# A feature-crossing tower on 8 cores: gathers that wait for tiles, layer 2's partial sums inside the loop, a GpSimd addition and another order of TensorE behind it

## The chip, the cores and the metric

One Trainium2 chip, 8 cores, each with TensorE (PE), VectorE (DVE), ScalarE (ACT), GpSimd (POOL) and SyncE (SP). Every core computes 128 of the 1024 samples by itself; no core waits for another. The metric is the device time of the slowest core, in us.

## The reference

39 embedding tables give a vector of 16 numbers each per sample (`x`, 39 x 16). Three layers follow, with h = 39, 128 and 128 rows of the layer before and 128 outputs each; then a small dense network of three layers.

```
e = stack([tbl_f[ids[:, f]] for f in range(39)], axis=1)     # (b, 39, 16)
prev = e
for k in range(3):
    z = einsum('bmd,bhd->bdmh', e, prev).reshape(b, 16, 39 * h)
    t = transpose(einsum('bdc,co->bdo', z, w[k]) + bias[k])   # (b, 128, 16)
    t = t / sqrt(sum(t * t over outputs and d))               # one norm per sample
    logit.append(t); prev = t
s = sum(concatenate(logit), axis=-1)                          # (b, 384): sums over d
h1 = relu(concatenate([s, dense_ctx]) @ W_top1 + b_top1)      # 512
h2 = relu(h1 @ W_top2 + b_top2)                               # 256
y = h2 @ W_top3                                               # 1
```

## The kernel before, in words

The program of each engine is written out by hand; semaphores order the engines. It has three stages.

**The head (layer 0).** 20 small tables are looked up on TensorE (one-hot matrices times table, line 835, six banks: `picked` counts them); VectorE masks and sums what was picked (lines 548 and 558, `x_ready`). The rows of the other 19 tables are gathered by indirect DMAs from GpSimd (line 304), 128 rows of 64 bytes each, numbered k = 0 to 18. The fields come in the order of `ORDER`, cut into chunks by `SIZE`; a chunk is either looked up (`NEAR`) or gathered (`FAR`, a semaphore `gathered` each). For chunk c VectorE forms the products of its fields with all fields up to its end (`products(c)`, line 570, `z_made`): pairs (m, h) with 16 numbers each, 838 pairs in all. These rows are cut into 7 blocks (`STARTS`, `ENDS`) of at most 128 pairs. `NEEDS` says how many chunks a block needs. Each block is worked in 4 tiles of 4 embedding positions (28 tiles, numbered n): TensorE turns a tile (`turn`, line 785, counted by `z_turned`), ScalarE copies it (line 416, `zf_ready`), TensorE contracts it with W0 (`contract`, lines 800 and 805 to 807, counted by `z_used`) three tiles behind the turn. In the last two blocks VectorE subtracts the high part (line 614, `zl_ready`). W0 is the sum of two loads (`fold_w0`, line 582); SP loads the first two blocks of it first, the rest behind (`w0_in`). Between its products and subtractions VectorE makes the low part of W1 in four pieces (`weight_low`, line 577).

**The loop (layers 1 and 2).** 32 units u = 0 to 31, 16 per layer, each for one d: TensorE makes 10 banks of 4 fields (lines 908 to 910, three matmuls a bank). Banks marked D are scaled and summed by VectorE (line 717, `d_item`); banks marked P are scaled by ScalarE (line 473) into `V`, and summed by GpSimd (line 321): `first_pair`, `second_pair`, `fifth_bank`, `both` (the two sums of pairs), `fold` and `finish`. VectorE merges both (lines 665, 671) and normalizes and adds the bias (line 685) into one of 8 slots of `TT` (`t_ready`). ScalarE squares it (line 438, `squared`). Every 4 units VectorE sums four slots into `SP` (`part_sum`, line 696); `sum_parts` (line 702) adds the parts.

**The tail.** The last unit's sums are added on TensorE into the bank `LASTB` by multiplication with the unit matrix: `sum_last_pair` for GpSimd's two pairs (line 938), two matmuls for VectorE's two sums (lines 960, 961). Then VectorE forms the last `TT` (line 751), ScalarE its squares, VectorE their sum (line 657), ScalarE the root (line 430), VectorE the reciprocal (line 758) and a diagonal matrix (line 765), with which TensorE turns and scales the last sum (`turn_sum`, line 890). `first_layer(f)` (lines 948, 950) is the part of the dense network's first layer that doesn't need layer 2; the rest (lines 969, 975, 981) follows the turn.

## Time and profile before

| | us |
|---|---|
| median of 3 runs (lowest to highest) | 288.72 (288.38 to 290.11) |
| the profiled execution | 288.93 |
| its span, slowest core | 286.8 |
| head, loop, tail on that core | 52.4, 221.3, 13.1 |

The profile shows one execution. The span runs from the first to the last instruction of a core; the profiled time is 2.1 us longer. Times in rows count from the core's first instruction. PE entries are modelled and overlap, so their sum may exceed the time passed. "Idle before <- X" names the work whose end released a waiting instruction.

### The profile page before, as it was taken

The page shows a single profiled execution, that of the slowest core. Times are in us where ns is not written, and L with a number is a line of the kernel's source. Part 1 is how long each engine was busy: PE and PEld are TensorE (multiplying, and loading weights), DVE is VectorE, ACT ScalarE, POOL GpSimd, SP SyncE. Part 2 cuts the span into 40 slices and gives each one's busy share as a digit, 9 for nine tenths or more (in the row PEclk, how much of TensorE's full clock was granted, in tenths as well). Part 3 has the DMA queues.
Part 4 walks back from the last instruction along what each step waited for, and adds up shares of the span by engine and source line. Part 5 has one row for each costly group of instructions (what it writes and reads, how often), then busy time and mean ns, then how long its engine had stood idle before and what let it go on. Part 6 is the DMA issues. An engine that isn't in the chain of part 4 may idle for free. (4 is left out here: it accounts for less than half of the span.)

```text
span 286.8 us, 5067 instructions; the slowest of 8 cores (283.6 to 286.8 us)
## 1 busy us (share of the span) xinstructions
PE 278.0 (97%) x1322; PEld 224.9 (78%) x1322; DVE 252.0 (88%) x807; ACT 228.3 (80%) x783; POOL 230.1 (80%) x214
## 2 busy tenths in 40 slices
PE   8598999999999999999999999999999999999996
PEld 8564668788788888878888888878888888888885
DVE  5698468896998999999999889999988898889882
ACT  3527845898996989898888888888998888888822
POOL 4688800389979899999999999889899999999920
PEclk9999999999999999999999999999999999999999
DMA  6946016500000000000400000000000000000000
GB/s 143 256 138 183 3 32 209 140 0 2 0 2 1 2 0 1 1 2 8 181 2 2 0 0 5 1 0 0 3 1 0 0 3 1 0 0 2 2 0 0
DMA packets 4562, 9.53 MB, mean 33 GB/s; under 512 B 1251, under 2 KB 2341, under 8 KB 4534
## 3 DMA queue, kind: packets, MB, share of 16 engines
q1 hardware_dynamic: 3782, 8.98, 11.0%
q0 software_dynamic: 608, 0.16, 0.6%
q8 instruction: 10, 0.16, 0.2%
q14 instruction: 18, 0.15, 0.2%
q10 hardware_dynamic: 144, 0.08, 0.1%
HBM read 9.22 MB, written 0.00 MB: 32 GB/s over the span
## 5 line engine op out<-in xcount | busy, mean ns | idle before, releaser
L321 POOL TENSOR_TENSOR ARENA<-ARENA 128x512 f32<-128x512 f32 x188 | 199.8, 1092 | 16.9 <-ACT ARENA L473 12.1
L473 ACT ACTIVATE ARENA<-bank,emb 128x128 f32<-128x128 f32 x636 | 179.6, 383 | 20.5 <-PE bank L910 17.8
L717 DVE SCALAR_TENSOR_TENSOR ARENA<-bank,emb,ARENA 128x128 f32<-128x128 f32 x518 | 149.6, 346 | 3.7 <-PE bank L910 1.6
L908 PE MATMUL bank<-WH,PH 128*128 128x512 f32 x320 | 125.8, 393 | 0.5 <-DVE ARENA L717 0.5
L910 PE MATMUL bank<-WH,PL 128*128 128x512 f32 x320 | 123.5, 386 | 0.0
L909 PE MATMUL bank<-WL,PH 128*128 128x512 f32 x320 | 122.8, 384 | 0.0
L908 PEld LDWEIGHTS bank<-WH,PH 128*128 128x128 f32 x320 | 60.1, 188 | 14.2 <-DVE ARENA L717 1.7
L910 PEld LDWEIGHTS bank<-WH,PL 128*128 128x128 f32 x320 | 60.0, 188 | 12.3
L909 PEld LDWEIGHTS bank<-WL,PH 128*128 128x128 f32 x320 | 60.2, 188 | 11.0
L304 POOL DMA_INDIRECT emb<-in_tbl,idx x19 | 26.4, 1387 | 9.2 <-issue 4.6
L717 DVE SCALAR_TENSOR_TENSOR ARENA<-bank,emb,ZERO 128x128 f32<-128x128 f32 x64 | 19.5, 348 | 8.9 <-PE bank L910 8.8
L785 PEld LDWEIGHTS bank<-eye,ARENA 128*120 128x120 f32 (+4 forms) x112 | 15.4, 182 | 10.5 <-issue 9.9
L800 PE MATMUL bank<-ARENA 120*128 120x512 f32 (+2 forms) x40 | 20.4, 602 | 1.2 <-issue 1.1
L570 DVE TENSOR_TENSOR ARENA<-emb 128x256 f32<-128x256 f32 (+9 forms) x10 | 15.5, 1554 | 6.2 <-DMA emb<-in_tbl,idx 6.1
L416 ACT COPY ARENA<-bank 120x512 f32<-120x512 f32 (+2 forms) x20 | 11.4, 597 | 11.0 <-PE bank L785 8.6
L314 POOL TENSOR_TENSOR ARENA<-ARENA 128x512 f32<-128x512 f32 x3 | 3.9, 1290 | 18.3 <-ACT ARENA L406 18.2
L785 PE MATMUL bank<-eye,ARENA 128*120 128x128 f32 (+4 forms) x112 | 16.0, 274 | 1.4 <-DVE ARENA L570 1.2
L438 ACT ACTIVATE ARENA<-ARENA 128x128 f32<-128x128 f32 x32 | 10.6, 331 | 5.4 <-DVE ARENA L685 4.2
L577 DVE TENSOR_TENSOR WL<-ARENA,WH 128x1248 fp32r<-128x1248 f32 x8 | 13.3, 1662 | 0.0
L685 DVE SCALAR_TENSOR_TENSOR ARENA<-bank,inv,BIAS 128x128 f32<-128x128 f32 x31 | 10.7, 346 | 0.2
L717 DVE SCALAR_TENSOR_TENSOR bank<-bank,emb,ARENA 128x128 f32<-128x128 f32 x30 | 10.6, 354 | 0.0
L393 ACT CAST WH<-ARENA 128x1248 fp32r<-128x1248 f32 x8 | 10.0, 1256 | 0.0
(104 smaller groups left out, 172.4 us busy)
## 6 DMA issues: line engine op xcount, KB each, us to landing
ARENA<-in_w SPq DMA_DIRECT2D x8, 624.0 KB, 4.6
ARENA<-in_near SPq DMA_DIRECT2D x4, 256.0 KB
ARENA<-in_wt SPq DMA_DIRECT2D x1, 768.0 KB
ARENA<-in_wt SPq DMA_DIRECT2D x1, 512.0 KB
ARENA<-in_near SPq DMA_DIRECT2D x1, 320.0 KB
ARENA<-in_w0a SPq DMA_DIRECT2D x1, 320.0 KB
ARENA<-in_w0b SPq DMA_DIRECT2D x1, 320.0 KB
emb<-in_tbl,idx POOLq DMA_INDIRECT x19
```

The lines of the kernel that those rows point to most:

```text
L304: nc.gpsimd.indirect_dma_start(out=emb[:, f * D:(f + 1) * D], out_offset=None, in_=tables[k], in_offset=bass.IndirectOffsetOnAxis(ap=idx[: ...
L321: return nc.gpsimd.tensor_tensor(dst, one, two, ALU.add)
L416: nc.scalar.copy(dst[0:r], TZ[n % NTZ][0:r, :]).then_inc(zf_ready, 1)
L473: ins = nc.scalar.activation(V[:, v % NV, O * i:O * i + O], U[place(g) % NRING][:, O * i:O * i + O], ACT.Copy, scale=X[:, m, u % D:u % D + 1])
L570: nc.vector.tensor_tensor(Z[:, r0:r1, :].rearrange("b (m h) d -> b m h d", m=s), X[:, 0:f + s, :].unsqueeze(1).to_broadcast([BC, s, f + s, ...
L577: nc.vector.tensor_tensor(WL[:, k, cut(q)], RAW[q], WHf[:, k, cut(q)], ALU.subtract).then_inc((w1l_ready, w2l_ready)[k], 1)
L717: nc.vector.scalar_tensor_tensor(dst, U[place(g) % NRING][:, O * i:O * i + O], X[:, m, u % D:u % D + 1], ZERO[:] if fresh else accD[:, u % ...
L785: ins = nc.tensor.transpose(TZ[n % NTZ][0:r, BC * e:BC * e + BC], Z[:, STARTS[i]:ENDS[i], TD * j + e], EYE)
L800: nc.tensor.matmul(T0[j][:], W0[0:r, i, :], ZF[0:r, n % NZF, :], start=(i == 0), stop=False).then_inc(z_used, 1)
L908: nc.tensor.matmul(dst, PH[:, k, d, :], WH[:, k, cols], start=True, stop=False)
L909: nc.tensor.matmul(dst, PH[:, k, d, :], WL[:, k, cols], start=False, stop=False)
L910: nc.tensor.matmul(dst, PL[:, k, d, :], WH[:, k, cols], start=False, stop=True).then_inc(u_ready, 1)
```

## The change

In the head: the order of fields moves the fourth gathered field behind all looked-up ones, where it is a chunk of its own (chunk 6, one field). Chunk 2 has three gathered fields. There are 835 pairs, and the blocks have other limits. The gather that waits for two picked banks is now k = 3 (`HELD`), and gathers 7 to 18 wait for a number of tiles to be turned (`AFTER_TURN`) or contracted (`AFTER_USE`). SP waits for the first three gathers before it loads the rest of W0.

In the loop and the tail: `sum_parts` takes the number of parts. In unit 30 VectorE adds the three finished parts of layer 2 into a free slot of `TT` that lies next to those of units 28, 29 and 30; behind the loop one sum over these four slots gives `SR`, ahead of line 751. The part sum of units 28 to 30 and the sum of four parts behind line 751 go. GpSimd does `both` for the last unit too. TensorE does two first layers, then VectorE's two sums, then GpSimd's one bank (4 matmuls instead of 8), then the other two first layers.

```diff
@@ -33,9 +33,9 @@
 LOOKED_UP = sorted((f for f in range(M) if TABLE_ROWS[f] <= 1280), key=lambda f: (TABLE_ROWS[f], f))
 GATHERED = [f for f in range(M) if TABLE_ROWS[f] > 1280]
 SMALL = len(LOOKED_UP)
-ORDER = LOOKED_UP[:8] + GATHERED[:4] + LOOKED_UP[8:] + GATHERED[4:]
+ORDER = LOOKED_UP[:8] + GATHERED[:3] + LOOKED_UP[8:] + GATHERED[3:]
 TILES = [-(-TABLE_ROWS[f] // 128) for f in LOOKED_UP]
-SIZE = [4, 4, 4, 4, 4, 4, 5, 4, 3, 3]
+SIZE = [4, 4, 3, 4, 4, 4, 1, 5, 4, 3, 3]
 FIRST = [sum(SIZE[:c]) for c in range(len(SIZE))]
 CHUNK_OF = [c for c, s in enumerate(SIZE) for _ in range(s)]
 NEAR = {0: 1, 1: 2, 3: 3, 4: 4, 5: 6}
@@ -43,8 +43,8 @@
 PAIRS = [(m, h) for f, s in zip(FIRST, SIZE) for m in range(f, f + s) for h in range(f + s)]
 CHUNK_ENDS = [sum(s * (f + s) for f, s in list(zip(FIRST, SIZE))[:c + 1]) for c in range(len(FIRST))]
 NBLK = 7
-STARTS = [0, 96, 216, 336, 462, 588, 710]
-ENDS = [*STARTS[1:6], 712, len(PAIRS)]
+STARTS = [0, 80, 206, 332, 458, 584, 707]
+ENDS = [*STARTS[1:6], 708, len(PAIRS)]
 ROWS = [e - s for s, e in zip(STARTS, ENDS)]
 NEEDS = [sum(e < end for e in CHUNK_ENDS) + 1 for end in ENDS]
 TD = BANK // BC
@@ -73,6 +73,9 @@
 NV = 8
 NTS = 8
 SUMD = 4
+HELD = 3
+AFTER_TURN = {7: 1, 8: 3, 12: 5, 13: 7, 14: 9, 15: 10, 16: 11, 17: 12, 18: 13}
+AFTER_USE = {9: 1, 10: 2, 11: 3}
 WCUT = 4
 
 
@@ -270,6 +273,7 @@
             sp.dma_start(EYE, a["eye"]).then_inc(eye_in, 16)
             for dst, src in ((W0A, a["w0a"]), (W0B, a["w0b"])):
                 sp.dma_start(dst[:, 0:FOLD1 * O], src[:, 0:FOLD1 * O]).then_inc(w0_first, 16)
+            sp.wait_ge(gathered[0], 16 * SIZE[FAR[0]])
             for dst, src in ((W0A, a["w0a"]), (W0B, a["w0b"])):
                 sp.dma_start(dst[:, FOLD1 * O:], src[:, FOLD1 * O:]).then_inc(w0_in, 16)
             sp.dma_start(cb0[:], a["b0"]).then_inc(b0_in, 16)
@@ -298,9 +302,13 @@
             pool.wait_ge(idx_in, 16)
             k = 0
             for n, c in enumerate(FAR):
-                if n == 1:
-                    pool.wait_ge(picked, 2)
                 for f in range(FIRST[c], FIRST[c] + SIZE[c]):
+                    if k == HELD:
+                        pool.wait_ge(picked, 2)
+                    if k in AFTER_TURN:
+                        pool.wait_ge(z_turned, AFTER_TURN[k])
+                    if k in AFTER_USE:
+                        pool.wait_ge(z_used, AFTER_USE[k])
                     nc.gpsimd.indirect_dma_start(
                         out=emb[:, f * D:(f + 1) * D], out_offset=None, in_=tables[k],
                         in_offset=bass.IndirectOffsetOnAxis(ap=idx[:, SMALL + k:SMALL + k + 1], axis=0),
@@ -368,6 +376,7 @@
                 finish(u - 1)
                 if u < NU - 1:
                     fifth_bank(u)
+            both(NU - 1)
 
         @block.scalar
         def _(act):
@@ -554,7 +563,7 @@
                 t, n = TBANKS[g][0], TILES[TBANKS[g][0]]
                 size = n * len(TBANKS[g])
                 dve.wait_ge(masked, g + 1)
-                f = t if t < 8 else t + 4
+                f = t if t < 8 else t + SIZE[2]
                 nc.vector.reduce_sum(X[:, f:f + len(TBANKS[g]), :],
                                      SELP[g][:, 0:size * D].rearrange("b (t e c) -> b t e c", c=n, e=D),
                                      axis=AX.X).then_inc(x_ready, 1)
@@ -601,9 +610,10 @@
             pick_sum(4)
             pick_sum(5)
             products(5)
+            products(6)
             dve.wait_ge(w0_in, 32)
             fold_w0(FOLD1, NBLK)
-            products(6)
+            products(7)
 
             def z_rest(n):
                 r = ROWS[n // NT]
@@ -613,12 +623,12 @@
                 high = tile_of(PHf[:, 1], n % NT)
                 nc.vector.tensor_tensor(z_low(n)[0:r], TZ[n % NTZ][0:r, :], high[0:r], ALU.subtract).then_inc(zl_ready, 1)
 
-            products(7)
             products(8)
+            products(9)
             dve.wait_ge(w0h_ready, 1)
             nc.vector.tensor_tensor(W0L, W0_SPLIT, tile_of(PHf[:, 0], NT - 1)[:, 0:(NBLK - SPLIT) * O],
                                     ALU.subtract).then_inc(w0l_ready, 1)
-            products(9)
+            products(10)
             weight_low(0, 0)
             for n in range(SPLIT_TILE, NT * NBLK):
                 z_rest(n)
@@ -697,9 +707,9 @@
                                      TT[:, first:u % NTS + 1, :].rearrange("b s o -> b o s"),
                                      axis=AX.X).then_inc(parts_ready, 1)
 
-            def sum_parts(k, dst):
-                dve.wait_ge(parts_ready, D // SUMD * k)
-                return nc.vector.reduce_sum(dst, SP[:, k - 1, :, :].rearrange("b q o -> b o q"), axis=AX.X)
+            def sum_parts(k, n, dst):
+                dve.wait_ge(parts_ready, D // SUMD * (k - 1) + n)
+                return nc.vector.reduce_sum(dst, SP[:, k - 1, 0:n, :].rearrange("b q o -> b o q"), axis=AX.X)
 
             for u in range(NU):
                 n = d_items(u)
@@ -743,25 +753,30 @@
                         nc.vector.reduce_sum(S0, U[SUM0 % NRING][:].rearrange("o (d b) -> o b d", d=TD),
                                              axis=AX.X).then_inc(s0_ready, 1)
                     if b == 4 and u == D + 3:
-                        sum_parts(1, SU[:, 0, :]).then_inc(sum_ready, 1)
+                        sum_parts(1, D // SUMD, SU[:, 0, :]).then_inc(sum_ready, 1)
+                    if b == 2 and u == NU - 2:
+                        dve.wait_ge(squared, NU - SUMD)
+                        sum_parts(2, D // SUMD - 1, TT[:, (NU - SUMD - 1) % NTS, :]).then_inc(chain, 1)
             merge_pool(NU - 2)
             finish(NU - 2)
 
+            dve.wait_ge(chain, 2 * LINK + 1)
+            dve.wait_ge(t_ready, NU - 1)
+            first = (NU - SUMD - 1) % NTS
+            nc.vector.reduce_sum(SR, TT[:, first:first + SUMD, :].rearrange("b s o -> b o s"), axis=AX.X).then_inc(chain, 1)
             dve.wait_ge(last_summed, 1)
             nc.vector.scalar_tensor_tensor(TT[:, (NU - 1) % NTS, :], LASTB[:, 0:O], inv[:, 1:2], BIAS[:, 1, :],
                                            ALU.mult, ALU.add).then_inc(t_ready, 1)
-            part_sum(NU - 2)
             sum_squares(2)
-            sum_parts(2, SR).then_inc(chain, 1)
 
             dve.wait_ge(rooted, 3)
             nc.vector.reciprocal(rr[:, 2:3], root[:, 2:3]).then_inc(chain, 1)
-            dve.wait_ge(chain, 2 * LINK + 2)
+            dve.wait_ge(chain, 2 * LINK + 3)
             nc.vector.scalar_tensor_tensor(ra[:, 2:3], rr[:, 2:3], -0.5, nrm[:, 2:3], ALU.mult, ALU.mult).then_inc(chain, 1)
             nc.vector.tensor_tensor(SU[:, 1, :], SR, TT[:, (NU - 1) % NTS, :], ALU.add).then_inc(sum_ready, 1)
-            dve.wait_ge(chain, 2 * LINK + 3)
+            dve.wait_ge(chain, 2 * LINK + 4)
             nc.vector.tensor_scalar(rb[:, 2:3], ra[:, 2:3], rr[:, 2:3], 1.5, ALU.mult, ALU.add).then_inc(chain, 1)
-            dve.wait_ge(chain, 2 * LINK + 4)
+            dve.wait_ge(chain, 2 * LINK + 5)
             nc.vector.tensor_scalar(DIAG[:, 1, :], EYE, rb[:, 2:3], rr[:, 2:3], ALU.mult, ALU.mult).then_inc(last_diag, 1)
             for f in range(1, F1 // 128, 2):
                 dve.wait_ge(h1_made, f + 1)
@@ -931,13 +946,6 @@
                         if u == D + 5:
                             turn_sum(1, TB[:, 2, :])
 
-            def sum_last_pair(s):
-
-                pe.wait_ge((pair1, pair2)[s], NU)
-                for i in range(PER):
-                    nc.tensor.matmul(LASTB[:, 0:O], EYE, W[:, (NU - 1) % 2, s, O * i:O * i + O],
-                                     start=(s == 0 and i == 0), stop=False)
-
             def first_layer(f):
 
                 cols = slice(128 * f, 128 * f + 128)
@@ -950,18 +958,21 @@
                     nc.tensor.matmul(HB[f][:, 0:BC], WT1[:, k, cols], SN[:, k, :], start=False, stop=False)
 
 
-            read(LAST + 3)
-            sum_last_pair(0)
             pe.wait_ge(top_in, 16 * 6)
             pe.wait_ge(sn_ready, 2)
             first_layer(0)
-            sum_last_pair(1)
+            first_layer(2)
+            read(LAST + 3)
             pe.wait_ge(d_item, d_items(NU))
-            nc.tensor.matmul(LASTB[:, 0:O], EYE, accD[:, (NU - 1) % 2, 0, :], start=False, stop=False)
-            nc.tensor.matmul(LASTB[:, 0:O], EYE, accD[:, (NU - 1) % 2, 1, :], start=False,
-                             stop=True).then_inc(last_summed, 1)
-            for f in range(1, F1 // 128):
-                first_layer(f)
+            nc.tensor.matmul(LASTB[:, 0:O], EYE, accD[:, (NU - 1) % 2, 0, :], start=True, stop=False)
+            nc.tensor.matmul(LASTB[:, 0:O], EYE, accD[:, (NU - 1) % 2, 1, :], start=False, stop=False)
+            pe.wait_ge(all_banks, NU)
+            for i in range(PER):
+                ins = nc.tensor.matmul(LASTB[:, 0:O], EYE, W[:, (NU - 1) % 2, 0, O * i:O * i + O], start=False,
+                                       stop=(i == PER - 1))
+            ins.then_inc(last_summed, 1)
+            first_layer(3)
+            first_layer(1)
             read(LAST + 2)
             turn_sum(2, S2B[:, 0:BC])
             pe.wait_ge(sn_ready, 3)
```

## Rows read from the trace of the kernel before

**Rows 1.** Table of cores: span in us, mean granted clock of TensorE.

```profile
core 1: 286.8 us, clock 1.000
core 3: 286.4 us, clock 0.994
```

**Rows 2.** Busy time by stage, core 1: PE, PEld, DVE, ACT, POOL, clock, DMA, GB/s.

```profile
52.40:273.70 221.30, 220.59 (x997) 182.10 (x996) 206.96 (x738) 197.60 (x729) 202.48 (x190) 1.00 0.03 11
```

**Rows 3.** TensorE in order of time, core 1: start, us, engine, line, operation.

```profile
24.17 0.60 PE L785 MATMUL bank<-eye,ARENA 128*120 128x128 f32 x4
...
51.61 0.50 PE L805 MATMUL bank<-PH 128*128 128x512 f32 x1 [0.15 <-DVE PL L614]
...
52.41 0.39 PE L908 MATMUL bank<-WH,PH 128*128 128x512 f32 x1
```

**Rows 4.** TensorE in order of time, core 3: tile 8 and unit 0.

```profile
24.22 0.60 PE L785 MATMUL bank<-eye,ARENA 128*120 128x128 f32 x4
...
51.94 0.39 PE L908 MATMUL bank<-WH,PH 128*128 128x512 f32 x1
```

**Rows 5.** Groups by form, VectorE, core 1: busy us, mean ns, idle before.

```profile
L570 DVE TENSOR_TENSOR ARENA<-emb 128x256 f32<-128x256 f32 x1 | 0.4, 425 | 0.0
```

**Rows 6.** VectorE in order of time, core 1, late head.

```profile
24.06 2.57 DVE L570 TENSOR_TENSOR ARENA<-emb 128x2320 f32<-128x2320 f32 x1
...
37.34 2.11 DVE L570 TENSOR_TENSOR ARENA<-emb 128x1872 f32<-128x1872 f32 x1 [3.02 <-DMA emb<-in_tbl,idx]
...
41.56 0.69 DVE L614 TENSOR_TENSOR PL<-bank,PH 124x512 fp32r<-124x512 f32 x1 [0.74 <-ACT PH L416]
...
45.45 0.69 DVE L614 TENSOR_TENSOR PL<-bank,PH 124x512 fp32r<-124x512 f32 x1 [0.61 <-ACT PH L416]
```

**Rows 7.** GpSimd in order of time, core 1: gathers 4, 14 and 18.

```profile
9.79 0.94 POOL L304 DMA_INDIRECT emb<-in_tbl,idx  x1 [1.62 <-PE bank L835]
...
24.49 2.96 POOL L304 DMA_INDIRECT emb<-in_tbl,idx  x1 [0.27 <-issue]
...
35.06 0.94 POOL L304 DMA_INDIRECT emb<-in_tbl,idx  x1 [0.27 <-issue]
```

**Rows 8.** VectorE in order of time, core 5: chunk 2.

```profile
13.01 0.96 DVE L570 TENSOR_TENSOR ARENA<-emb 128x768 f32<-128x768 f32 x1 [1.28 <-DMA emb<-in_tbl,idx]
```

**Rows 9.** The chain of waits, core 1, tail: start, us, what.

```profile
273.76 1.16 PE bank L938 x8
...
275.98 0.89 PE bank L938 x8
...
277.32 0.41 PE bank L948 x2
277.73 0.64 PE bank L950 x4
```

**Rows 10.** VectorE in order of time, core 1, tail.

```profile
275.76 0.35 DVE L685 SCALAR_TENSOR_TENSOR ARENA<-bank,inv,BIAS 128x128 f32<-128x128 f32 x1
277.36 0.35 DVE L751 SCALAR_TENSOR_TENSOR ARENA<-bank,inv,BIAS 128x128 f32<-128x128 f32 x1 [1.25 <-PE bank L961]
277.62 0.58 DVE L696 TENSOR_REDUCE ARENA<-ARENA 128x128 f32<-128x384 f32 x1
...
278.26 1.02 DVE L702 TENSOR_REDUCE ARENA<-ARENA 128x128 f32<-128x512 f32 x1
279.21 0.15 DVE L758 RECIPROCAL rr<-root 128x1 f32<-128x1 f32 x1
...
279.92 0.35 DVE L765 TENSOR_SCALAR ARENA<-eye,rb,rr 128x128 f32<-128x128 f32 x1
```

**Rows 11.** GpSimd in order of time, core 1: its last two operations.

```profile
273.12 1.68 POOL L321 TENSOR_TENSOR ARENA<-ARENA 128x512 f32<-128x512 f32 x2 [0.33 <-ACT ARENA L473]
```

**Rows 12.** ScalarE in order of time, core 1: the last root.

```profile
278.38 0.20 ACT L430 ACTIVATE root<-nrm 128x1 f32<-128x1 f32 x1 [0.23 <-DVE nrm L657]
```

**Rows 13.** VectorE in order of time, core 1: the start of unit 31.

```profile
268.50 0.61 DVE L717 SCALAR_TENSOR_TENSOR ARENA<-bank,emb,ZERO 128x128 f32<-128x128 f32 x2 [0.52 <-PE bank L910]
```

## The prediction

> **What bounds the kernel now.** I read the table of cores first, then busy time by stage, then each engine's instructions in order of time. The time is that of the slowest core: core 1 spans 286.8 us and core 3 286.4 [rows 1]. In the stage row from 52.4 to 273.7 us TensorE is busy for 220.59 of 221.30 us at the full granted clock, ahead of VectorE (206.96), GpSimd (202.48) and ScalarE (197.60) [rows 2]. These are the 32 units of layers 1 and 2. No matmul in them changes, so nothing can be won there; the change can only move the 52.4 us ahead of them (the head) and the 13 us behind (the tail). The first matmul of unit 0 starts at 52.41 us on core 1 and at 51.94 us on core 3 [rows 3, 4]. From there to the end it is 286.8 - 52.41 = 234.4 us on the one and 286.4 - 51.94 = 234.5 us on the other. So cores differ by their heads alone, and what counts in the head is the core whose unit 0 starts last.
>
> In the head, TensorE turns and contracts 28 tiles (7 blocks of 4). On core 1 tile 8, the first of block 2, is turned at 24.17 us [rows 3]; from then on it works tile after tile for 28.2 us. What can set the start of unit 0 is therefore (a) when tile 8 can be turned and (b) whether VectorE keeps up at the end. The last contraction at 51.61 waited 0.15 us for VectorE's subtraction of line 614 [rows 3]: (b) is close.
>
> The chain of waits in the tail runs over TensorE alone from 273.76 to the transpose of the last sum, three first layers of 1.05 us behind 277.32 [rows 9]. But VectorE runs a second chain beside it: the last tile's sum (line 751) at 277.36, then squares, root and diagonal, done at 279.92 + 0.35 = 280.27 [rows 10]. TensorE is free at 277.32 + 3 x 1.05 = 280.47. The two are within 0.2 us, so shortening one alone would give nothing.
>
> **Part 1, chunks and blocks (head).** A product chunk costs by its elements: 256 take 425 ns and 2320 take 2.57 us [rows 5, 6], so (2570 - 425)/2064 = 1.04 ns an element, or 16.6 ns for a pair (16 elements), and 0.16 us for the instruction. Chunk 2 has 3 fields now: 3 x 11 = 33 pairs instead of 48, 15 x 16.6 = 0.25 us less ahead of tile 0. Chunks 3 and 4 shrink by 4 pairs each (60 and 76): tile 4 can come 0.38 us sooner. Tile 8 needs 333 pairs where it needed 336, in one instruction more: -0.05 + 0.16 = +0.1 us. Where TensorE's own tiles 0 to 7 set tile 8, as on cores 1 and 3, the head gains 0.25 us; where VectorE sets it, it loses 0.1, on cores that are early anyway. The block heights (80, 126, 126, 126, 126, 124, 128 rows) change no count of instructions; all turns and contractions move 128 or 512 columns as before, so nothing.
>
> Some cores also wait for a gather ahead of chunk 2: core 5 1.28 us [rows 8]. Three gathers instead of four, with the rest of W0 held back, should end that. Core 5 is not the slowest here, so it isn't in the sum.
>
> From tile 8 to unit 0 core 1 needs 52.41 - 24.17 = 28.24 us and core 3 51.94 - 24.22 = 27.72 [rows 3, 4]: with tile 8 at nearly the same time, core 1 is last because it loses 0.52 us on the way, with no row that says this must come back. If it doesn't, core 3 is the last, with 51.94 - 0.25 = 51.69, a gain of 0.72 us; if it does, 0.25. I take 0.45, in the middle.
>
> **Part 2, the gathers' order and waits (head).** Gather 3 now waits for the second picked bank, as gather 4 did: on core 1 that was over at 9.79 [rows 7]. So every gather from the third slot on is one slot later. A free slot is 0.94 + 0.27 = 1.21 us; one that meets a running product takes up to 2.96 + 0.27 = 3.2 us: the gather at 24.49 ended at 27.45, 0.82 us behind the end of the product that ran from 24.06 to 26.63 [rows 6, 7]. The new waits for turned and used tiles I cost at nothing: gather 18 waits for tile 12. At 28.24/20 = 1.4 us a tile behind the 24.17 of tile 8 that is turned by 24.17 + 5 x 1.4 = 31.2 us [rows 3], and gather 18 started at 35.06 [rows 7]. GpSimd has nothing else queued behind its gathers until the end of the head.
>
> Behind the last gather stand VectorE's last chunk (37.34, after 3.02 us of waiting), four low parts of W1 and eight subtractions, and at their end the contraction that waited 0.15 us. VectorE's spare time in this stretch is at least 0.74 + 0.61 = 1.35 us [rows 6]. One free slot (1.21) fits in; a blocked one (3.2) costs 1.9. I take nothing, with 0 and +1.9 as ends: the nearest row is that of the last gather (35.06), which was free because VectorE was then waiting for gathers.
>
> On a gather and a product at once, the Trainium skill (SBUF — State Buffer, Who interferes with whom) says that whichever of a GpSimd instruction that reads SBUF and a VectorE instruction with two SBUF inputs starts first keeps the shared ports and the other waits. The trace agrees for gathers behind products (that 0.82 us). By the rule, a product behind a gather would wait too, up to 0.94 us each by the row of a free gather: a rival below.
>
> **Part 3, SP waits for the first gathers.** Behind the wait in SP's queue stand the rest of W0 (2 x 320 KB), b0 and the first quarter of W1. The rest of W0 is folded just ahead of the product at 24.06 [rows 6], while the third gather lands by some 10 to 13 us (core 5 had its four at 13.01 [rows 8]). Cover: over 10 us. Nothing.
>
> **Part 4, the tail.** Before, the order was 8 records of the last pairs (1.16 us), one first layer (0.41 + 0.64), 8 more (0.89), two VectorE sums (0.45): line 751 at 277.36 [rows 9, 10]. After it: two first layers (2 x 1.05), the two sums (0.45), 4 matmuls in 8 records (0.89): 3.44 us from 273.76, to 277.20; if the first record keeps the 0.27 by which 1.16 exceeds 0.89, 277.47. So line 751 moves by -0.1 to +0.15 us: I take 0.
>
> GpSimd adds the two banks (both) for those four matmuls. Its last two operations, 512 and 128 columns, took 1.68 us from 273.12 [rows 11], so the next ends at 274.80 + 1.34 = 276.1 (four fifths of 1.68), at most 274.80 + 1.68 = 276.5. TensorE arrives there at 273.76 + 2.10 + 0.45 = 276.3. So it costs 0 to 0.2 us; I take 0.
>
> VectorE now adds SR ahead of line 751: 1.02 to 1.1 us (the same form as line 702) from 275.76 + 0.35, done by 277.2, in the 1.25 us that it waited [rows 10]. Nothing, with 0.1 us to spare. In return lines 696 (0.58) and 702 (1.02) leave the chain behind line 751. The first ran beside ScalarE's square. The second held up the reciprocal: the root ended at 278.38 + 0.20 = 278.58 [rows 12], the reciprocal started at 279.21 [rows 10], so 0.63, less the 0.05 or so from one engine to the next: -0.6 us. The diagonal is then done at 279.7. TensorE has two first layers behind line 751's input, not three: 277.3 + 2.1 = 279.4, no longer last. The tail gains 0.6 us, between 0.3 and 0.8.
>
> The three-part sum inside unit 30 costs VectorE 0.58 (as line 696); it is hidden by the 0.52 us that VectorE waits ahead of unit 31 [rows 13]. Without that cover it would delay VectorE's last items, and so line 751, by at most 0.58 us.
>
> **Sum.** 0.45 + 0.6 = 1.05 us. Against the profiled execution, 288.93 us (286.8 of span), that is 287.88; that execution lies 0.21 us above the median of 288.72, so 287.7 for the median. About 1%, 2.9 us, is what a measurement of this kernel tells from no change, so I call this no change, on its lower side.
>
> **Rivals.**
> - Later gathers win (slower). The last chunk comes over 1.35 us later, and from there each us goes into the start of unit 0. Place: VectorE from the last chunk to the last contraction. With two blocked slots instead of free ones the last gather is 2 x (3.2 - 1.21) + 1.21 = 5.2 us late: +3.8 us in the head, -0.6 in the tail: 291.9. With one, 3.2 - 1.35 - 0.6 = +1.25: 290.0. For it: the wait of 0.15 us on line 614. Against it: the last chunk waited 3.02 us for its gathers [rows 6], so a late gather meets an idle VectorE more often than a running one. Chance 0.13, at 290.0.
> - Gathers hold products. A product on the way to tile 8 that starts behind a gather waits up to 0.94 us; with two, +1.9 - 1.05: 289.6. Against it: no product in before is longer than its elements say. Chance 0.04.
> - Tail without gain: line 751 is late by GpSimd's 0.2 and the sum in the loop by 0.4, so 0.6 is used up: 288.3. Chance 0.15.
> - Larger gain: core 1's 0.52 us go, core 3, whose mean clock of 0.994 [rows 1] says that it lost time to the lower granted level in its head, loses none and starts unit 0 at 51.5 (tile 4's 0.38 instead of tile 0's 0.25), and the tail gives its upper end: 0.9 + 0.8 = 1.7, so 287.0. Chance 0.18.
> - The change doesn't do what it says: the gates never hold a gather, as costed above. That is within the forecast.
>
> **How the numbers follow.** Forecast 0.50, at 287.7. The range reaches from the larger gain (287.0, less 0.6, by which the profiled execution lay above the lowest run of before, 288.38) to just short of the first rival: 286.4 to 289.7. Over 1% faster needs 2.9 us, 1.2 more than the larger gain: 0.07. Over 1% slower needs two blocked slots: 0.05. Within: 0.88.
>
> **What would show it.** Right: the reciprocal starts within 0.1 us of the root's end; SR's sum lies ahead of line 751; the transpose of the last sum starts about 0.6 us sooner, measured from the last unit's end; unit 0 starts at 51.7 to 52.2 us on the last core; gathers are never seen waiting for a tile. Wrong: unit 0's start set by line 614 with no idle time on VectorE after the last chunk; TensorE idle ahead of the four matmuls of the added banks; line 751 later than its before by over 0.3 us.

## The result, and the profile after

The changed kernel takes 286.77 us (median of 12 runs, 286.0 to 287.92) against 289.12 us of the kernel before beside it (12 runs, 287.82 to 291.05): a ratio of 0.9928, 95% interval 0.9906 to 0.995. That is 2.35 us, or 0.7%. The forecast was 287.7. The profiled execution took 286.61 us where 287.88 had been worked out for it, so the change gave 2.3 us there and not 1.05. Executions in which one die ran longer at a lower granted clock, or which took over 1.5% more than the fastest of the same kernel, are left out of all ratios and medians below.

The table of cores after (span in us, mean granted clock), the last core and the first. It answers to [rows 1]: the spread is 1.6 us, and all eight cores show the full clock.

```profile
core 3: 284.6 us, clock 1.000
...
core 6: 283.0 us, clock 1.000
```

Busy time by stage, core 3, from the start of unit 0 to the last unit's end (columns as in [rows 2]). TensorE is busy for 220.64 of 221.39 us; before it was 220.59 of 221.30. The middle is untouched.

```profile
50.81:272.20 221.39, 220.64 (x998) 182.16 (x997) 207.22 (x739) 197.59 (x729) 202.56 (x190) 1.00 0.03 11
```

TensorE in order of time on core 3: tile 8, the last contraction, unit 0. Unit 0 starts at 50.81 us on the last core; before it was 52.41 there [rows 3]. The head gained 1.6 us, not 0.45. Tile 8 is turned at 22.26, not 24.2 [rows 3, 4], and it waits 0.88 us for VectorE's products, where the prediction had TensorE's own tiles setting it. The last contraction now waits 0.54 us for VectorE's subtraction; before it was 0.15.

```profile
22.26 0.71 PE L800 MATMUL bank<-eye,ARENA 128*126 128x128 f32 x4 [0.88 <-DVE ARENA L579]
...
50.01 0.50 PE L820 MATMUL bank<-PH 128*128 128x512 f32 x1 [0.54 <-DVE PL L624]
...
50.81 0.40 PE L923 MATMUL bank<-WH,PH 128*128 128x512 f32 x1
```

VectorE on core 3: the first pick, chunk 3, the last chunk and what follows. The pick begins at 8.24 us; on the same core before it was 9.76. Behind the last products (37.58, after 3.10 us of waiting for a gather) VectorE has no idle time left, where before it had 0.74 and 0.61 us [rows 6].

```profile
8.24 0.69 DVE L557 TENSOR_TENSOR ARENA<-bank,MASK 128x512 f32<-128x512 f32 x1 [0.93 <-PE bank L850]
...
14.48 1.16 DVE L579 TENSOR_TENSOR ARENA<-emb 128x960 f32<-128x960 f32 x1
...
37.58 2.11 DVE L579 TENSOR_TENSOR ARENA<-emb 128x1872 f32<-128x1872 f32 x1 [3.10 <-DMA emb<-in_tbl,idx]
39.61 1.45 DVE L586 TENSOR_TENSOR WL<-ARENA,WH 128x1248 fp32r<-128x1248 f32 x1
40.98 0.68 DVE L624 TENSOR_TENSOR PL<-bank,PH 124x512 fp32r<-124x512 f32 x1
```

GpSimd on core 3: gathers 3, 7, 8, 9 and 18. Gather 3 is held to 8.57. Gathers 8 and 9 do wait for tiles (0.62 and 1.22 us). Gather 18 starts at 35.23, against 35.06 [rows 7].

```profile
8.57 0.94 POOL L312 DMA_INDIRECT emb<-in_tbl,idx  x1 [1.22 <-PE bank L850]
...
13.87 0.94 POOL L312 DMA_INDIRECT emb<-in_tbl,idx  x1 [0.27 <-issue]
15.43 1.03 POOL L312 DMA_INDIRECT emb<-in_tbl,idx  x1 [0.62 <-PE bank L800]
17.68 1.55 POOL L312 DMA_INDIRECT emb<-in_tbl,idx  x1 [1.22 <-PE bank L815]
...
35.23 0.94 POOL L312 DMA_INDIRECT emb<-in_tbl,idx  x1 [0.27 <-issue]
```

The chain of waits in the tail, core 3, which answers to [rows 9]: two first layers, the two sums, the four matmuls of the added banks (eight records), and then VectorE and ScalarE, no longer TensorE.

```profile
272.20 0.41 PE bank L956 x2
272.61 0.64 PE bank L958 x4
...
274.80 0.92 PE bank L971 x8
...
275.74 0.36 DVE ARENA L768
...
277.72 0.36 DVE ARENA L780
...
278.16 0.47 PE bank L905 x2
```

VectorE, ScalarE and GpSimd in the tail (answers to [rows 10 to 12]). The sum of line 766 fills VectorE's wait and ends at 275.71, 0.03 us ahead of line 768. The reciprocal starts 0.04 us behind the root's end, where it was 0.63. GpSimd's third operation ends at 274.48, before TensorE reads the added banks.

```profile
274.67 1.04 DVE L766 TENSOR_REDUCE ARENA<-ARENA 128x128 f32<-128x512 f32 x1
...
277.00 0.17 DVE L773 RECIPROCAL rr<-root 128x1 f32<-128x1 f32 x1 [0.27 <-ACT root L439]
```
```profile
276.76 0.20 ACT L439 ACTIVATE root<-nrm 128x1 f32<-128x1 f32 x1 [0.23 <-DVE nrm L667]
```
```profile
271.57 2.91 POOL L329 TENSOR_TENSOR ARENA<-ARENA 128x512 f32<-128x512 f32 x3 [0.33 <-ACT ARENA L482]
```

From unit 0's start to the end it was 234.4 us, and is 284.6 - 50.81 = 233.8: the tail gained 0.6 us, on every core of this execution (233.6 to 233.9 us, where it was 234.4 to 234.5). The rest, 1.6 of 2.2 us of span, is the head's. The experiments are about that.

### The profile page after: what moved, and what is told of

Read it like the earlier page. It is cut to its first block and busy times, and to the rows that moved or that the text cites. A ratio compares the mean times of both kernels' runs of the same rounds, so it can differ in the third digit from the quotient of the medians.

```text
span 284.6 us, 5056 instructions; the slowest of 8 cores (283.0 to 284.6 us)
## 1 busy us (share of the span) xinstructions
PE 276.6 (97%) x1314; PEld 223.4 (78%) x1314; DVE 251.6 (88%) x808; ACT 228.6 (80%) x783; POOL 230.3 (81%) x215
## 5 line engine op out<-in xcount | busy, mean ns | idle before, releaser
L925 PEld LDWEIGHTS bank<-WH,PL 128*128 128x128 f32 x320 | 60.0, 188 | 12.3
L312 POOL DMA_INDIRECT emb<-in_tbl,idx x19 | 25.3, 1331 | 10.4 <-issue 3.8
L800 PEld LDWEIGHTS bank<-eye,ARENA 128*126 128x126 f32 (+3 forms) x112 | 15.4, 182 | 11.5 <-issue 8.6
L579 DVE TENSOR_TENSOR ARENA<-emb 128x256 f32<-128x256 f32 (+10 forms) x11 | 15.5, 1422 | 7.7 <-DMA emb<-in_tbl,idx 7.5
L815 PE MATMUL bank<-ARENA 126*128 126x512 f32 (+1 forms) x40 | 20.2, 595 | 0.0
L425 ACT COPY ARENA<-bank 126x512 f32<-126x512 f32 (+1 forms) x20 | 11.4, 588 | 9.8 <-PE bank L800 5.2
L800 PE MATMUL bank<-eye,ARENA 128*126 128x128 f32 (+3 forms) x112 | 16.2, 275 | 2.0 <-DVE ARENA L579 2.0
```

What stands on the lines that cost most here:

```text
L312: nc.gpsimd.indirect_dma_start(out=emb[:, f * D:(f + 1) * D], out_offset=None, in_=tables[k], in_offset=bass.IndirectOffsetOnAxis(ap=idx[: ...
L425: nc.scalar.copy(dst[0:r], TZ[n % NTZ][0:r, :]).then_inc(zf_ready, 1)
L579: nc.vector.tensor_tensor(Z[:, r0:r1, :].rearrange("b (m h) d -> b m h d", m=s), X[:, 0:f + s, :].unsqueeze(1).to_broadcast([BC, s, f + s, ...
L800: ins = nc.tensor.transpose(TZ[n % NTZ][0:r, BC * e:BC * e + BC], Z[:, STARTS[i]:ENDS[i], TD * j + e], EYE)
L815: nc.tensor.matmul(T0[j][:], W0[0:r, i, :], ZF[0:r, n % NZF, :], start=(i == 0), stop=False).then_inc(z_used, 1)
L925: nc.tensor.matmul(dst, PL[:, k, d, :], WH[:, k, cols], start=False, stop=True).then_inc(u_ready, 1)
```

## The experiments

All ratios are to the kernel before, run beside each. Spans are medians by core over the executions compared, in us. The row "before" is the kernel before as it ran beside held4 (26 executions); beside other kernels its medians differ, most on core 1 (up to 286.7). held6 rests on 2 executions, late_gates on 3, paced on 4 and no_gates on 5; the others rest on 9 to 12.

| Kernel | Ratio [95%] | Cores 0, 1, 2, 3 | Cores 4, 5, 6, 7 |
|---|---|---|---|
| before | 1 | 285.3 285.7 285.4 286.4 | 284.4 284.9 284.1 284.6 |
| changed | 0.9928 [0.9906, 0.995] | 283.4 283.6 283.6 283.9 | 283.9 283.1 283.9 283.6 |
| tail_only | 0.9987 [0.9963, 1.0011] | 284.8 285.1 284.7 285.8 | 284.8 283.8 283.6 285.9 |
| sp_wait_only | 1.0021 [0.9991, 1.0051] | 285.4 286.4 285.6 286.8 | 283.9 284.1 284.0 284.4 |
| no_sp_wait | 0.996 [0.993, 0.9991] | 283.5 284.6 284.0 284.1 | 284.3 283.0 283.1 283.6 |
| held4 | 0.9964 [0.9936, 0.9993] | 284.5 284.8 284.5 285.6 | 283.3 283.3 283.2 283.4 |
| held6 | 1.0117 [1.0056, 1.0178] | 288.2 288.1 288.8 287.0 | 283.8 283.6 283.2 283.1 |
| held2 | 1.0017 [0.999, 1.0044] | 285.6 286.8 286.3 285.6 | 283.7 283.6 283.9 284.0 |
| no_gates | 1.0169 [1.0106, 1.0233] | 283.3 290.3 283.4 290.8 | 283.4 283.5 283.4 283.7 |
| early_gates | 0.993 [0.9892, 0.9969] | 284.0 283.9 283.6 283.8 | 283.6 283.1 283.8 283.3 |
| late_gates | 1.012 [1.0058, 1.0183] | 283.1 286.4 284.6 287.6 | 283.7 283.4 283.3 283.5 |
| paced | 1.0132 [1.0091, 1.0172] | 289.8 288.5 289.3 288.4 | 289.8 289.4 289.6 289.2 |
| low_first | 1.0 [0.9964, 1.0035] | 284.5 285.4 284.9 285.4 | 284.1 283.1 284.6 283.7 |
| gate6 | 0.9947 [0.9917, 0.9976] | 283.5 283.8 283.6 283.5 | 283.4 283.6 284.1 283.8 |

The table already points to the place. Before, cores 0 to 3 (one die) are the late ones. Holding gathers and gating gathers move cores of this die far more than cores 4 to 7; only paced moves all eight.

**The tail alone.** The kernel before with the edits of the loop and the tail, and none of the head.

> The loop's and the tail's edits alone; the head (order of fields, blocks, waits of SP and GpSimd) is that of the kernel before. Theory (the tail is worth what the distance from unit 0's start to the end shows, 234.4 us before and 233.8 after): 0.6 us less, a ratio of 0.998. Rival (the two parts share one gain, because an early head also moves the tail's engines): 1.000. In the trace the distance from unit 0's first matmul to the end is 233.8 us on every core; the head's range over the cores is that of before (49.2 to 52.4 us).

Measured: on core 0 unit 0 to the end is 285.3 - 51.48 = 233.8 us, so the 0.6 us are there, and the head is as before (first picks at 8.9 to 9.7 us on cores 0 to 3). The expected 233.8 us holds on six cores; cores 1 and 7 took 235.3 and 235.5. There the granted clock fell to 0.50, the lower level (1.2 GHz), behind two short waits of TensorE. TensorE and a stage (columns as in [rows 2]) of core 7, then TensorE of core 0:

```profile
276.90 0.46 PE L903 MATMUL bank<-ARENA 128*128 128x128 f32 x2 [0.35 <-DVE ARENA L778]
277.71 1.84 PE L978 MATMUL bank<-ARENA 128*128 128x128 f32 x8 [0.36 <-ACT ARENA L464]
279.35 2.94 PE L984 MATMUL bank<-ARENA 128*128 128x128 f32 x16
```
```profile
278.00:280.00 2.00, 2.00 (x12) 2.00 (x12) 0.58 (x2) 0.56 (x2) 0.00 (x0) 0.50 0.00 0
```
```profile
279.68 1.16 PE L978 MATMUL bank<-ARENA 128*128 128x128 f32 x8 [0.35 <-ACT ARENA L464]
280.67 1.95 PE L984 MATMUL bank<-ARENA 128*128 128x128 f32 x16
```

Of the 96 traced cores with the new tail (eight in each of twelve kernels), 12 lose about 1.6 us in this way; of the 16 with the old tail none does. The wait for the diagonal (0.35 us) is new, but 16 traces are too few to call it the cause. So 0.6 us is the gain of a tail at the full clock. The ratio, 0.9987, agrees with 0.6 us (0.9979) and with nothing.

**SP's wait.** Added to the kernel before, and taken from the changed one:

```diff
+            sp.wait_ge(gathered[0], 16 * SIZE[FAR[0]])
```
```diff
-            sp.wait_ge(gathered[0], 16 * SIZE[FAR[0]])
```

> The kernel before with SP's wait alone (there for the first four gathers). Theory 1 (the held-back loads free the early head): picks begin by 8.3 us on all cores and chunk 2 waits for no gather, 1.0 to 1.3 us less, a ratio of 0.9955 to 0.9965. Theory 2 (chunks and the held gather do it): 1.000, and some cores' picks still begin at 8.8 to 9.8 us.

> The changed kernel without SP's wait for the first three gathers: the rest of W0 is loaded at once. Theory 1 (the held-back loads are what lets VectorE begin its picks at 7.4 to 8.3 us on all cores, where four cores of before began at 8.8 to 9.8): the picks are late again on some cores, and 1.0 to 1.3 us of the head's 1.5 are lost, a ratio of 0.997 to 0.9975. Theory 2 (the smaller chunk 2 and the held gather 3 do it): no change against the changed kernel, 0.993.

Measured: alone it does nothing, and the picks of cores 0 to 3 stay at 8.9 to 9.3 us. Without it they begin at 7.0 to 8.1 us on all cores, as in the changed kernel. So SP's wait is not what brings the picks forward. Whether it is worth up to 1 us in the changed kernel stays open: 0.996 lies between what the two theories expected, and the intervals of no_sp_wait and of the changed kernel overlap.

**The held gather.** `HELD` is the first gather that stands behind the wait for the two pick multiplications. Here it is 4, then 6 and 2.

```diff
-HELD = 3
+HELD = 4
```

> The changed kernel, except that gather 3 no longer stands behind the wait for the two pick multiplications: four gathers go out ahead of it, as before the change, while the third chunk stays at three members and all other waits stay. Theory 1 (what brings the picks forward on cores 0 to 3 is that only three gathers' traffic and descriptor work lies ahead of them): the first pick begins at 8.8 to 9.8 us on cores 0 to 3, as before the change, tile 0 is turned 1 to 2 us later there, and the ratio to the kernel before is 0.996 to 1.001. Theory 2 (the shorter third chunk alone makes the head shorter, by products that need only three rows): the picks begin at 7.0 to 8.3 us on all cores, unit 0 of the loop at 49.5 to 51, ratio 0.991 to 0.995.

Measured: theory 1. The first picks begin at 8.87 to 9.14 us on cores 0 to 3 and at 6.92 to 7.45 on cores 4 to 7; die 0's cores are 0.9 to 1.7 us slower than in the changed kernel, die 1's not. (The two ratios' intervals overlap; it is the spans by die that tell.) What is the mechanism? In the four kernels with four gathers ahead of the wait (before, tail_only, sp_wait_only, held4) the pick of cores 0 to 3 began 0.82 to 1.30 us behind the end of the fourth gather, in 16 cases out of 16. That is 2.23 to 3.40 us behind the start of TensorE's own picks. On cores 4 to 7 this distance was 1.14 to 1.17 us, in 16 cases out of 16, while the fourth gather still ran. TensorE's picks and VectorE before, cores 1 and 5:

```profile
6.24 2.92 PE L835 MATMUL bank<-ARENA 128*128 128x128 f32 x24
...
9.47 0.69 DVE L548 TENSOR_TENSOR ARENA<-bank,MASK 128x512 f32<-128x512 f32 x1 [2.05 <-PE bank L835]
```
```profile
6.66 5.12 PE L835 MATMUL bank<-ARENA 128*128 128x128 f32 x40
...
7.81 0.69 DVE L548 TENSOR_TENSOR ARENA<-bank,MASK 128x512 f32<-128x512 f32 x1
```

In the changed kernel the distance is 1.15 to 1.40 us on seven cores; on core 3, its last one, it is still 2.10.

If that is a rule, two gathers more must shift it by two slots:

> The changed kernel, except that gathers 3, 4 and 5 go out ahead of the wait for the pick multiplications, so that six stand ahead of it; all other waits stay. In all four kernels with four gathers ahead of it the first pick on cores 0 to 3 began 0.8 to 1.3 us after the end of the last gather ahead of the wait, on cores 4 to 7 while that gather still ran. Theory 1 (on cores 0 to 3 TensorE's signal comes through only when GpSimd has paused for about a microsecond after a gather): the first pick begins 0.8 to 1.4 us after the end of gather 5 on cores 0 to 3, at about 11 to 12 us, and at 7.0 to 8.3 us on cores 4 to 7; the ratio is 1.003 to 1.012. Theory 2 (what delays it is the traffic of the transfers, of which gather 3 is one more): the picks of cores 0 to 3 begin at 8.8 to 10 us, without following the end of gather 5; ratio 0.996 to 1.003.

Measured: theory 1's mechanism on three of the four cores. The picks begin at 11.72, 12.34, 10.27 and 11.28 us on cores 0 to 3 (1.39, 1.72 and 0.89 us behind the end of gather 5 on cores 0, 1 and 3, where 0.8 to 1.4 was expected; core 2's came while it ran), and at 7.4 to 7.9 on cores 4 to 7. On core 1, TensorE's weight loads, VectorE and GpSimd:

```profile
6.21 2.75 PEld L850 LDWEIGHTS bank<-ARENA 128*128 128x128 f32 x24
```
```profile
12.34 0.69 DVE L557 TENSOR_TENSOR ARENA<-bank,MASK 128x512 f32<-128x512 f32 x1 [4.93 <-PE bank L850]
```
```profile
9.68 0.94 POOL L312 DMA_INDIRECT emb<-in_tbl,idx  x1 [0.27 <-issue]
12.67 0.94 POOL L312 DMA_INDIRECT emb<-in_tbl,idx  x1 [2.05 <-PE bank L850]
```

TensorE's loads for three banks of picks (24, eight a bank) are through by 8.96 us, yet both engines that wait for its signal see it at 12.3 to 12.7. On core 5 of the same run the loads run from 6.69 on, and VectorE starts at 7.89. So on cores 0 to 3 both engines see TensorE's signal late while gathers follow each other. With one gather more held, from held4 to the changed kernel, they see it 0.6 to 1.3 us sooner, core by core (a slot is 1.2 us). The Trainium skill (Perfetto Trace Analysis, Tensor Engine Instruction (MATMUL, LD_WEIGHTS)) says that the profile only estimates a matmul's end and that the signal goes out when PSUM has acknowledged the bytes; so TensorE's own rows cannot show which part is late, and no run here shows it.

Does holding one more gain again?

> The changed kernel, except that gather 2 too stands behind the wait for the two pick multiplications. Theory 1 (the signal that the picks wait for comes about 1 us after the last gather ahead of the wait): with gather 1 ending at 5.4 to 6.4 us the picks of all cores begin when the one-hot tables are done, at 7.0 to 7.7 us, up to 0.8 us sooner than in the changed kernel; gather 2 comes 2.2 to 3.0 us later, and the third chunk's product at 13 to 14.5 us has its rows still in time; ratio 0.988 to 0.993. Theory 2 (gather 2 now lands too late): VectorE waits 0.5 us or more for it at the third chunk, tile 0 is turned later, and the ratio is 0.993 to 0.998.

Measured: the picks do begin at 7.3 to 7.8 us on all cores, as theory 1 had it, but the time is 1.0017. Theory 2's price is small (VectorE waits 0.27 us for gather 2 on core 3). What both missed is the tiles that follow. On cores 0 and 1 a ScalarE copy waits 2.28 and 2.38 us at 15 to 18 us, TensorE runs dry, and the granted clock is 0.73 and 0.64 at 20 to 24 us.

**The gates.** All waits of gathers 7 to 18 taken from the changed kernel:

```diff
-AFTER_TURN = {7: 1, 8: 3, 12: 5, 13: 7, 14: 9, 15: 10, 16: 11, 17: 12, 18: 13}
-AFTER_USE = {9: 1, 10: 2, 11: 3}
+AFTER_TURN = {}
+AFTER_USE = {}
```

> The changed kernel without the waits of gathers 7 to 18 for tiles; the wait of gather 3 and that of SP stay. Theory (the gates only delay: on the slowest core of after gathers 8, 9, 16 and 18 were released by TensorE, VectorE's last chunk came as late as 37.58 us, and line 624 held the last contraction up by 0.54 us): the last chunk comes 0.5 to 1 us sooner on those cores, unit 0 starts 0.3 to 0.5 us sooner, a ratio of 0.991 to 0.992. Rival (the gates keep GpSimd and the DMAs out of the way of VectorE or of the table loads): slower than the changed kernel, 0.995 or more.

Measured: 1.0169, on the rival's side, though it is ScalarE that stands, which neither theory had named. The waits that the prediction costed at nothing are worth 2.4% of the time. (Of the four gathers that the expectation calls released by TensorE, only 8 and 9 waited longer than the usual 0.27 us on core 3.) Six cores are as good as in the changed kernel; cores 1 and 3 lose 7 us. ScalarE, then TensorE, on core 1, and the stages (columns as in [rows 2]) of core 3:

```profile
16.02 0.58 ACT L425 COPY ARENA<-bank 80x512 f32<-80x512 f32 x1 [1.99 <-remote]
17.53 0.58 ACT L425 COPY ARENA<-bank 80x512 f32<-80x512 f32 x1 [0.92 <-remote]
25.61 0.58 ACT L425 COPY ARENA<-bank 126x512 f32<-126x512 f32 x1 [7.50 <-remote]
```
```profile
19.18 1.93 PE L800 MATMUL bank<-eye,ARENA 128*126 128x128 f32 x16
26.24 1.97 PE L815 MATMUL bank<-ARENA 126*128 126x512 f32 x2 [5.13 <-issue]
```
```profile
16.00:20.00 4.00, 2.14 (x4) 0.80 (x4) 3.93 (x7) 1.16 (x2) 3.13 (x4) 0.71 0.90 269
20.00:24.00 4.00, 1.03 (x2) 0.00 (x0) 4.00 (x4) 0.57 (x1) 3.25 (x3) 0.50 0.89 182
24.00:28.00 4.00, 3.85 (x12) 2.74 (x13) 1.05 (x2) 0.09 (x2) 3.46 (x3) 0.51 0.55 162
```

TensorE turns four tiles at 19.18 to 21.11; ScalarE, which only copies them, takes the first at 25.61. The profile calls what released it "remote". TensorE then idles, and on core 3 the granted clock falls to 0.50, the lower level. The load on the DMA engines alone does not explain it: from 12 to 24 us they were busy for 0.79 to 0.93 of the time on core 0, which has no such wait, and for 0.76 to 0.94 on core 1.

Yet the gates hold little: on core 1 of the changed kernel the one longer gap is 0.68 us ahead of gather 7, where 0.27 is usual. Which of them count? First the early ones alone (`AFTER_USE` stays), then the late ones alone:

```diff
+AFTER_TURN = {7: 1, 8: 3}
```
```diff
+AFTER_TURN = {12: 5, 13: 7, 14: 9, 15: 10, 16: 11, 17: 12, 18: 13}
+AFTER_USE = {}
```

> The changed kernel with the waits of gathers 7 to 11 alone; gathers 12 to 18 wait for nothing. Theory 1 (what the waits keep off is ScalarE standing still at 14 to 28 us on cores 1 and 3, and it is the gathers issued at 13 to 20 us that do it): the spans of cores 1 and 3 are 283 to 285 us as in the changed kernel, no wait of ScalarE's copies over 3 us there, and cores 0, 3 and 4, where the last gathers had come latest, gain up to 0.5 us; ratio 0.989 to 0.994. Theory 2 (any run of gathers ahead of the tiles does it): ScalarE stands still for 4 us or more after 20 us on cores 1 and 3, their spans are 286 to 291, ratio 1.000 to 1.020.

> The changed kernel with the waits of gathers 12 to 18 alone; gathers 7 to 11 wait for nothing. Theory 1 (the gathers of 13 to 20 us hold ScalarE on cores 1 and 3): these cores stand at 289 to 291.5 us as without any of the waits, the others at 283 to 284, ratio 1.010 to 1.023. Theory 2 (any run of gathers ahead of the tiles does it, so that holding the later ones ends it sooner): ScalarE's longest wait on cores 1 and 3 is under 4 us and their spans 284 to 288, ratio 0.993 to 1.008.

Measured: early_gates 0.993 and cores 1 and 3 at 283.9 and 283.8, theory 1: the five waits at 13 to 20 us are enough. With late_gates both cores are late again, and the ratio, 1.012, is in theory 1's range. How much the late waits save is not known. By the three executions compared the two cores lose 3 to 4 us, but over all seven their medians are 289.7 and 289.9, a loss of 6. The profiled execution is the fastest of the seven (287.78), so its ScalarE waits (3.08 and 3.26 us on core 1) cannot decide for theory 2.

Is it the tile that a gather waits for, or the pause? The pauses of the next kernel are for landings of earlier gathers:

```diff
-AFTER_TURN = {7: 1, 8: 3, 12: 5, 13: 7, 14: 9, 15: 10, 16: 11, 17: 12, 18: 13}
-AFTER_USE = {9: 1, 10: 2, 11: 3}
+AFTER_LANDING = {7: 1, 9: 2, 13: 3}
...
+                    if k in AFTER_LANDING:
+                        pool.wait_ge(gathered[AFTER_LANDING[k]], 16 * SIZE[FAR[AFTER_LANDING[k]]])
```

> The changed kernel without the waits of gathers 7 to 18 for tiles; in their place three pauses that have nothing to do with tiles: gather 7 waits until gather 3 has landed, gather 9 until gathers 4 to 8 have, gather 13 until 9 to 12 have. Theory 1 (the pauses of GpSimd let TensorE's signals through, whatever it waits for): no wait of a ScalarE copy over 4 us on cores 1 and 3 before 26 us, their spans 283 to 287 us, though the last gather may land up to 4 us later; ratio 0.990 to 1.003. Theory 2 (it matters that a gather follows the tiles): ScalarE waits of 4.5 us or more on cores 1 and 3 as without any of the waits, their spans 289 to 292; ratio 1.010 to 1.023.

Measured: cores 1 and 3 stand out no more (288.5 and 288.4 beside 289.2 to 289.8), and "remote" waits of ScalarE are 0.93 us there at most. That is theory 1's pause. But all cores lose about 5 us, more than it allowed, and the ratio is in theory 2's range: gather 9 waited 4.73 us on core 1, and the last gather came at 38.89. Core 3 had one ScalarE wait of 5.34 us, which theory 1 had excluded. It stands where cores 4 to 7 wait 3.58 to 3.60 us, and TensorE contracted at granted clocks of 0.77 and 0.50 ahead of it. So pauses take the stall away too, but cost nearly as much as it did; a gate that asks for a tile holds a gather only when tiles are late.

**Two versions meant to be faster.** VectorE's first low part of W1 moved into its wait for the last gather:

```diff
-            products(10)
             weight_low(0, 0)
+            products(10)
```

> The changed kernel, except that VectorE makes the first low part of layer 1's weights (1.45 us) ahead of the last chunk's products, in its wait for the last gather (1.93 us on core 1 and 3.10 us on core 3 in the changed kernel), not behind them. Theory 1 (on cores 0, 3 and 4 the end of the head is VectorE's unbroken run behind the last products, by which TensorE's last contraction waits 0.54 us): that wait is under 0.2 us, unit 0 begins 0.4 to 0.6 us sooner on these cores and as before on the others, and the time goes from 0.993 to 0.990 to 0.9925 of the kernel before. Theory 2 (the spread between executions, not this wait, sets the slowest core): the ratio stays at 0.992 to 0.995.

Measured: 1.0, slower than the changed kernel; both theories wrong. VectorE and the stages on core 1:

```profile
33.56 1.45 DVE L586 TENSOR_TENSOR WL<-ARENA,WH 128x1248 fp32r<-128x1248 f32 x1
39.13 2.11 DVE L579 TENSOR_TENSOR ARENA<-emb 128x1872 f32<-128x1872 f32 x1 [4.13 <-DMA emb<-in_tbl,idx]
```
```profile
36.00:37.00 1.00, 1.00 (x7) 0.67 (x6) 0.00 (x0) 0.44 (x1) 0.00 (x0) 1.00 0.79 190
37.00:38.00 1.00, 1.00 (x6) 0.51 (x5) 0.00 (x0) 0.59 (x1) 0.00 (x0) 1.00 0.96 372
```

The last gather ended at 35.82, and its rows came 3.3 us later, where they came 1.45 us behind it on core 1 of the changed kernel. Over the cores it is 3.12 to 3.66 us on seven and 1.38 on core 7, and 1.33 to 1.48 on all eight in the changed kernel. The low part frees a quarter of W1's buffer, SP waits for just that (`w1l_ready`), and a quarter of W2 (624 KB) starts at 36 us, into the gather's landing: 190 and 372 GB/s where the changed kernel moves nothing in the same microseconds. That is not all of the loss: the last unit 0 begins at 51.10 us, 0.3 later than in the changed kernel's trace, and the three slowest cores (1, 3 and 6) each lose 1.6 us in the tail, as cores 1 and 7 of tail_only did.

Last, a gate one gather earlier, and none late:

```diff
-AFTER_TURN = {7: 1, 8: 3, 12: 5, 13: 7, 14: 9, 15: 10, 16: 11, 17: 12, 18: 13}
+AFTER_TURN = {6: 1, 7: 2, 8: 3}
```

> The changed kernel with the waits of the early gathers moved one gather ahead (gather 6 waits for the first turned tile, 7 for the second, 8 for the third, 9 to 11 as they were for used tiles) and no waits of gathers 12 to 18. In the changed kernel ScalarE takes the first turned tile 0.7 us after its turning began on cores 4 to 7, and 0.7 to 1.7 us after on cores 0 to 3, where gather 6 runs at that time. Theory 1 (on cores 0 to 3 TensorE's signals come late while gathers follow each other, so that a pause at gather 6 brings the first turned tiles through sooner, and without the late waits the last gather is no later): ScalarE takes the first turned tile at 0.7 to 1.0 us on all cores, unit 0 begins at 48.8 to 50.2 us on all, ratio 0.988 to 0.992. Theory 2 (the pause only shifts the later gathers by 0.5 to 1 us, and VectorE's run behind the last products ends the head): the last products begin at 36.5 to 38 us, unit 0 at 50 to 51 us, ratio 0.992 to 0.997.

Measured: the steps of theory 1 hold, its time doesn't. ScalarE takes the first turned tile 0.67 to 0.92 us behind its turning on all cores, and unit 0 begins at 49.28 to 50.03 us. Core 1, ScalarE, in this kernel and in the changed one (turned from 12.80 and from 12.55):

```profile
13.72 2.04 ACT L425 COPY ARENA<-bank 80x512 f32<-80x512 f32 x4 [1.21 <-PE bank L800]
```
```profile
14.26 0.58 ACT L425 COPY ARENA<-bank 80x512 f32<-80x512 f32 x1 [1.54 <-issue]
```

The ratio is 0.9947, no better than the changed kernel's. The medians by core are the same within 0.5 us; what is left is which of eight cores is late in an execution. In the trace it is core 0, by 1.6 us lost in the tail and not by its head. In the changed kernel 15 of 96 spans show a mean clock below 1, with a median of 285.0 us against 283.5, and they are the slowest core in 7 of 12 executions. No version here beat the changed kernel.

## Why the prediction was right or wrong

- **Where the time is** (head and tail, the middle untouched): right. 220.64 of 221.39 us, and 233.6 to 233.9 us from unit 0 to the end on all cores.
- **Part 4, the tail:** right at the full clock: 0.6 us, by the mechanism named. The reciprocal follows the root by 0.04 us, line 768 is not later, the banks that GpSimd adds are ready at 274.48, TensorE idles 0.35 us for the diagonal. That this tail loses 1.6 us where the granted clock falls in it (12 of 96 traced cores) was in no term. The sum in the loop is hidden: VectorE's wait ahead of unit 31 shrank from 0.52 [rows 13] to 0.39 us.
- **Part 1, the head's 0.45:** the term that was mis-sized. It measured 1.6 us. What it priced fits cores 4 to 7 with held4, which are 0.9 to 1.6 us faster than before, 0.6 of it the tail; but no run has the chunks and blocks alone, so 0.25 us for chunk 2 is not shown. The rest of cores 0 to 3, 0.9 to 1.7 us from held4 to the changed kernel, is not in the sum at all.
- **Part 2, gather 3 behind the picks:** the step that failed. "Every gather from the third slot on is one slot later" saw only its price. The gain, that the picks of cores 0 to 3 come a slot sooner, was visible before: GpSimd waited 1.62 us for a pick on core 1 [rows 7], and the first pick began at 8.75 to 9.76 us on cores 0 to 3 and at 7.44 to 7.81 on cores 4 to 7. The working went by the slowest cores' late head and compared no single instruction over all eight.
- **Part 2, the gates "at nothing", "gathers are never seen waiting for a tile":** wrong. Gathers 8 and 9 wait 0.62 and 1.22 us on core 3, and without the gates the kernel is 2.4% slower than with them. The comparison made was that of a late gather (18 against tile 12); the waits that work are the early ones, of gathers 7 to 11 (early_gates).
- **Part 3, SP's wait, "nothing":** not refuted, as sp_wait_only and no_sp_wait leave it.
- **Rival 1, later gathers win:** its mechanism is there on cores 0, 3 and 4, VectorE without idle time behind the last products and 0.46 to 0.54 us of waiting at the last contraction; it is the first of the prediction's own signs of being wrong. But it costs that half microsecond and not 1.25 or more: core 3's last gather ended at 36.17 us, against 34.64 before, 1.5 us later where a blocked slot had been put at 3.2.
- **Rival 2, gathers hold products:** not seen. Chunk 3's product starts at 14.48 us while gather 7 runs (13.87 to 14.81), and takes the 1.16 us that its elements ask for. The Trainium skill (SBUF — State Buffer, Who interferes with whom) lets whichever comes first keep the ports; the trace agrees only for gathers behind products: gather 8 ended at 16.46, 0.82 us behind that product's end.
- **"Larger gain", 287.0:** the rival nearest to the measured 286.77, but for another cause. It counted core 1's 0.52 us and core 3's clock; the cause, signals that come late on one die, was among no rivals. So it is luck that the time lies within 286.4 to 289.7: the lower end came from this rival. Two of the signs of being right failed too: unit 0 starts at 50.81 us on the last core and not at 51.7 to 52.2, and gathers do wait for tiles.

**What stays open.** Why TensorE's signals are late on cores 0 to 3 alone; why the long waits without gates fall on cores 1 and 3; why the kernel before, which has no gates either, lost less there (its longest "remote" wait of a ScalarE copy is 1.44 us); and whether the new order in the tail makes the clock fall there. Shown is that the number of gathers ahead of a wait sets the first, and that holding gathers 7 to 11 removes the second.

## What to carry to other kernels

Compare one early instruction on all cores before pricing a change from the slowest core: here a start that differed by 1 to 2 us between dies, with the same work ahead, was a signal seen late, and what ran at that time was the suspect. A wait that seems to hold nothing can still count (2.4% here) if it stops a queue just when others fall behind; take it out alone to learn its price. And before work is moved into an idle gap, read who waits for its result, queues of transfers too: what it frees may collide with what the gap was waiting for.

## What the runs showed of the hardware that was not expected

- On cores 0 to 3 VectorE and GpSimd saw TensorE's pick 0.82 to 1.72 us behind the end of the last gather ahead of the wait, in 19 of 20 cases with four or six gathers; on cores 4 to 7 VectorE saw it while gathers ran, in 20 of 20.
- With ungated gathers ScalarE stood for 7.50 us on core 1 and 4.58 us on core 3 ahead of a copy; on core 1 the four tiles had all been turned 4.5 us before. On core 3 the granted clock fell to 0.50 once TensorE had run dry.
- A transfer of 624 KB that started with a gather's rows in flight made them land 3.12 to 3.66 us behind the gather's end on seven cores, where it was 1.33 to 1.48.
- In the tail, two waits of TensorE of some 0.35 us each were followed by a granted clock of 0.50 and a loss of 1.6 us on 12 of 96 traced cores, and by the full clock on the others.
